# Routed rows added into token sums in DRAM, with one expert's two weight transfers announced apart, in a transformer block on one core

## What was changed

- Each scattered row carries five more numbers: its token's row number, its two experts and their two weights. Rows of `xs_d` grow from 512 to 517 floats. Slots that no token takes carry row numbers behind the tokens' and the expert number -1.
- `y_d`, the gathers and the weighting at the end are gone. The weight of each row is applied where VectorE copies a block's result out of PSUM, and GpSimd adds the 128 rows to `acc_d` in DRAM with an indirect DMA that accumulates; each of these waits until the one ahead of it has landed. `acc_d` starts with the sums and the shared experts' results, the residual divided by gb beforehand. At the end `acc_d` is loaded, multiplied by gb and stored.
- The weight transfers of the block loop move from GpSimd's queue to SyncE's, and `w1` and `w2` are announced each with a semaphore of its own; the loads of a block's rows move from SyncE's queue to GpSimd's.
- For batches 1 to 3 the output products of the first two token tiles are made for three of four hidden slices first, and the last slice after it. The update of a tile's sum is one operation of VectorE where it was two.

```diff
         self.h2_d = d("h2_d", [B * S, D], F32)
-        self.xs_d = d("xs_d", [NBLK * PB, D], F32)
-        self.y_d = d("y_d", [NBLK * PB, D], F32)
+        self.xs_d = d("xs_d", [NBLK * PB, RW], F32)
+        self.acc_d = d("acc_d", [B * S + NBLK * PB, D], F32)
...
+                if v < 5:
+                    sp.dma_start(K.mod_d[:, v * D:(v + 1) * D], W.mrow[:, v % 2]).then_inc(mod_out[v % 2], 16)
+                else:
+                    sp.dma_start(K.mod_d[:, 0:D], W.mrow[:, v % 2]).then_inc(mod_out[v % 2], 16)
+                    sp.dma_start(K.mod_d[:, v * D:(v + 1) * D], W.msgn[:, :]).then_inc(mod_out[v % 2], 16)
...
+                if v == 5:
+                    ch.after(nc.vector.reciprocal(W.msgn[:, :], m))
...
+        self.chain.after(nc.gpsimd.memset(self.h_w[:, :, D + 1:D + 3], -1.0))
+        pool.wait_ge(self.named, 16 * TB)
+        for t in range(TB):
+            self.chain.after(nc.gpsimd.tensor_scalar(self.h_w[:, t, D:D + 1], self.h_w[:, t, D:D + 1], float(B * S + t * P),
+                                                     None, ALU.add))
...
+        tiles(x, x, row(3), ALU.mult, ch.sem)
...
+                    if r:
+                        pool.wait_ge(N.xs_zero, 16 * (r // TB))
+                        N.chain.after(nc.gpsimd.tensor_scalar(N.h_w[:, :, D:D + 1], N.h_w[:, :, D:D + 1], float(TB * P), None, ALU.add))
+                    pool.dma_start(K.xs_d[r * P:(r + n) * P].rearrange("(t p) n -> p t n", p=P), N.h_w[:, 0:n]).then_inc(N.xs_zero, 16)
...
                 def keep(b):
                     sp.wait_ge(base_ok, b * TB + TB)
-                    sp.dma_start(K.sum_d[b].rearrange("t p n -> p t n"), bt[:, :, :]).then_inc(bt_out, 16)
...
+                sp.dma_start(K.acc_d[LAST * S:B * S].rearrange("(t p) n -> p t n", p=P), N.x[:, :, :]).then_inc(last_out, 16)
...
-                weights(ring1[:, 2], None, 2, pre_in[2], None)
+                weights(ring1[:, 2], None, 2, pre1_in[2], None)
+                sp.wait_ge(xs_out[LAST], 16 * TB * TOP)
                 for b in range(B):
-                    sp.wait_ge(xs_out[b], 16 * TB * TOP)
-                sp.wait_ge(tab_ok, 1)
-                load_x(0, 0)
-                load_x(1, 1)
-                sp.wait_ge(bs_ok, 1)
-                load_x(2, 2)
-                load_x(3, 3)
-                for b in range(B):
-                    sp.dma_start(gb4[:, b], K.mod_d[b:b + 1, 5 * D:6 * D].broadcast_to([P, D])).then_inc(g4_in, 16)
+                    sp.dma_start(gb4[:, b], K.mod_d[b:b + 1, 0:D].broadcast_to([P, D])).then_inc(g4_in, 16)
                 sp.wait_ge(sh_o, LAST * TB)
                 for e in (1, 2):
-                    weights(None, ring2[:, e], e, None, pre_in[e])
-
-                def store(k, v):
-                    sp.wait_ge(yo_ok, k + 1)
-                    sp.dma_start(K.y_d[bass.ds(k * PB, PB), :], yo[:, v]).then_inc(y_out[v], 16)
-
-                def step(j, u):
-                    k = j * XS + u
-                    if left(j, u, XS):
-                        sp.wait_ge(tr, k + 1)
-                        load_x(k + XS, u)
-                    if past(j, u, 1):
-                        store(k - 1, (u + 1) % 2)
-
-                blocks(sp, step)
-
-                def load_sum(b):
-                    sp.dma_start(total[b][:, :, :], K.sum_d[b].rearrange("t p n -> p t n")).then_inc(s_in[b], 16)
-
-                store(NBLK - 1, (NBLK - 1) % 2)
-                sp.wait_ge(tr, NBLK)
-                load_sum(0)
+                    weights(None, ring2[:, e], e, None, pre2_in[e])
+                sp.wait_ge(pre1_in[0], 16)
+                sp.sem_inc(landed1, 1)
+                sp.wait_ge(pre2_in[0], 16)
+                sp.sem_inc(landed2, 1)
+                keep(2)
+                for e in range(1, RS):
+                    sp.wait_ge(pre1_in[e], 16)
+                    sp.sem_inc(landed1, 1)
+                    sp.wait_ge(pre2_in[e], 16)
+                    sp.sem_inc(landed2, 1)
+                sp.wait_ge(tab_ok, 1)
+                sp.sem_inc(step_p, 1)
+
+                def expert(e, i, s):
+
+                    sp.wait_ge(oo, sp.value_load(lead[0:1, bass.ds(e - 2, 1)], min_val=1, max_val=NBLK))
+                    sp.sem_inc(step_p, 1)
+                    sp.dma_start(ring1[:, s].rearrange("p c s n -> p (c s n)").bitcast(F32),
+                                 K.w1s_d[bass.ds(e, 1)].rearrange("a p c s n -> (a p) (c s n)")).then_inc(rw1_in[s], 16)
+                    sp.dma_start(ring2[:, s].rearrange("p f s n -> p (f s n)").bitcast(F32),
+                                 K.w2s_d[bass.ds(e, 1)].rearrange("a p f s n -> (a p) (f s n)")).then_inc(rw2_in[s], 16)
+                    sp.wait_ge(rw1_in[s], i * 16)
+                    sp.sem_inc(landed1, 1)
+                    sp.wait_ge(rw2_in[s], i * 16)
+                    sp.sem_inc(landed2, 1)
+
+                with sp.Fori(1, E // RS) as i:
+                    for s in range(RS):
+                        expert(i * RS + s, i, s)
+                for e in range(E // RS * RS, E):
+                    expert(e, e // RS, e % RS)
+
                 for v in range(2):
-                    sp.wait_ge(y_out[v], 16 * ((NBLK - v + 1) // 2) + 16)
-                sp.wait_ge(r_in[turns[AHEAD - 1]], 32)
-                load_sum(1)
+                    sp.wait_ge(y_out[v], 16 * ((NBLK - v + 1) // 2))
+                for b in range(B):
+                    sp.dma_start(got[:, b * TB:(b + 1) * TB] if b < LAST else N.x[:, :, :], K.acc_d[b * S:(b + 1) * S].rearrange("(t p) n -> p t n", p=P)
+                                 ).then_inc(a_in[b], 16)
                 for i, t in enumerate(turns):
                     sp.wait_ge(o_ok, i + 1)
-                    sp.dma_start(K.out[t // TB, (t % TB) * P:(t % TB + 1) * P, :], at[:, i % NA]).then_inc(o_out[i % NA], 16)
-                for i in range(NA):
-                    sp.wait_ge(o_out[i], 16 * (NT // NA))
+                    sp.dma_start(K.out[t // TB, (t % TB) * P:(t % TB + 1) * P, :], done(t)).then_inc(o_out, 16)
+                sp.wait_ge(o_out, 16 * NT)
 
             @block.gpsimd
             def _(pool):
...
+                    pool.wait_ge(xs_out[b], 16 * TB * TOP)
                 pool.wait_ge(tab_ok, 1)
 
-                def expert(e, i, s):
-
-                    pool.wait_ge(oo, pool.value_load(lead[0:1, bass.ds(e - 2, 1)], min_val=1, max_val=NBLK))
-                    pool.sem_inc(step_p, 1)
-                    pool.dma_start(ring1[:, s].rearrange("p c s n -> p (c s n)").bitcast(F32),
-                                   K.w1s_d[bass.ds(e, 1)].rearrange("a p c s n -> (a p) (c s n)")).then_inc(rw_in[s], 16)
-                    pool.dma_start(ring2[:, s].rearrange("p f s n -> p (f s n)").bitcast(F32),
-                                   K.w2s_d[bass.ds(e, 1)].rearrange("a p f s n -> (a p) (f s n)")).then_inc(rw_in[s], 16)
-                    pool.wait_ge(rw_in[s], i * 32)
-                    pool.sem_inc(landed, 1)
-
-                with pool.Fori(1, E // RS) as i:
-                    for s in range(RS):
-                        expert(i * RS + s, i, s)
-                for e in range(E // RS * RS, E):
-                    expert(e, e // RS, e % RS)
-
-                for v in range(2):
-                    pool.wait_ge(y_out[v], 16 * ((NBLK - v + 1) // 2) + 16)
-                for i, t in enumerate(turns):
-                    n = i % (RS * XS)
-                    if i >= RS * XS:
-                        pool.wait_ge(o_ok, i - RS * XS + 1)
-                    if i >= AHEAD:
-                        pool.wait_ge(r_in[turns[i - AHEAD]], 32)
-                    for k in range(TOP):
-                        pool.indirect_dma_start(out=got[:, n * TOP + k], out_offset=None, in_=K.y_d,
-                                                in_offset=bass.IndirectOffsetOnAxis(ap=pos[:, k, t:t + 1], axis=0)
-                                                ).then_inc(r_in[t], 16)
+                def load_x(k, u):
+                    pool.dma_start(xg[:, u], K.xs_d[bass.ds(k * PB, PB), :]).then_inc(x_in[u], 16)
+
+                def place(v, u):
+                    pool.indirect_dma_start(out=K.acc_d, out_offset=bass.IndirectOffsetOnAxis(ap=dest[:, u:u + 1], axis=0),
+                                            in_=yo[:, v], in_offset=None, compute_op=ALU.add).then_inc(y_out[v], 16)
+
+                load_x(0, 0)
+                load_x(1, 1)
+                pool.wait_ge(bs_ok, 1)
+                load_x(2, 2)
+                load_x(3, 3)
+                pool.wait_ge(last_out, 16)
+                pool.wait_ge(bt_out, 16 * LAST)
+
+                def step(j, u):
+                    k = j * XS + u
+                    if left(j, u, XS):
+                        pool.wait_ge(meta_ok, k + 1)
+                        pool.sem_inc(step_q, 1)
+                        load_x(k + XS, u)
+                    if past(j, u, 1):
+                        pool.wait_ge(yo_ok, k)
```

(194 more changed lines are left out.)

68 lines of the change are left out of this document (26 added, 42 removed).

## What the kernel has to compute

```python
def _experts_all(x, g, gb, w1, b1, w2, b2):
    y = jax.nn.gelu(jnp.einsum('bsd,edf->bsef', x, g) + gb, approximate=False)
    y = y * (jnp.einsum('bsd,edf->bsef', x, w1) + b1)
    return jnp.einsum('bsef,efd->bsed', y, w2) + b2

aff = jax.nn.sigmoid(jnp.einsum('bsd,de->bse', x, wa))
topk_p, topk_i = jax.lax.top_k(aff, K)                       # K = 2 of E = 16
topk_p = topk_p / jnp.sum(topk_p, axis=-1, keepdims=True)
combine = jnp.sum(jax.nn.one_hot(topk_i, E, dtype=x.dtype) * topk_p[..., None], axis=2)
routed = jnp.einsum('bsed,bse->bsd', _experts_all(x, rg, rgb, rw1, rb1, rw2, rb2), combine)
shared = jnp.sum(_experts_all(x, sg, sgb, sw1, sb1, sw2, sb2), axis=2)
return x + shared + routed        # and then: x1 + gb * this, gb kept at least 0.25 from zero
```

## The kernel as it stood

| what | value |
|---|---|
| time, median of 3 runs | 1444.2 us (1442.79 to 1448.61) |
| the profiled execution | 1446.76 us, its span 1445.1 us |
| TensorE busy | 1355.2 us, 94% of the span |
| VectorE, ScalarE, GpSimd busy | 58%, 46%, 27% |
| granted TensorE clock, mean | 0.982 of full speed |
| DMA queues, share of 16 engines | hardware 59.3%, software 17.7% |
| weight transfers of the block loop (`s_ring<-w1s_d`), 13 of 2,048 KB | 9.2 us from issue to landing |

### Profiler output for the unedited kernel

How to read it: one execution, slowest core, us unless ns; L and a number is a source line. 1 busy time by engine, 2 the same in 40 slices (tenths; PEclk the granted TensorE clock), 3 DMA queues, 4 the chain that set the end, 5 groups by cost and what they waited for, 6 DMA issues and landing times. The chain is left out here.

```text
span 1445.1 us, 23314 instructions
## 1 busy us (share of the span) xinstructions
PE 1355.2 (94%) x7060; PEld 1139.1 (79%) x7060; DVE 833.7 (58%) x1710; ACT 671.1 (46%) x1551; POOL 385.4 (27%) x309
## 2 busy tenths in 40 slices
PE   6899987999999999999999999997999999998993
PEld 3666776888888888888888888886877787887872
DVE  5787744656666666656766666663463443343448
ACT  3333426666666566666667656662312232222322
POOL 0343462100003090030830305504635000000035
PEclk9999999999999999999999999997999999999997
DMA  9999867999887668776899766846459588888248
GB/s 292 378 380 343 317 251 244 355 322 310 293 318 252 222 225 313 238 279 227 278 356 347 245 203 225 296 178 233 164 179 342 180 335 305 330 291 329 98 153 284
DMA packets 172842, 394.21 MB, mean 273 GB/s; under 512 B 23848, under 2 KB 81260, under 8 KB 160736
## 3 DMA queue, kind: packets, MB, share of 16 engines
q1 hardware_dynamic: 155520, 297.04, 59.3%
q0 software_dynamic: 17248, 96.22, 17.7%
HBM read 245.84 MB, written 146.83 MB: 272 GB/s over the span
## 5 line engine op out<-in xcount | busy, mean ns | idle before, releaser
L1112 ACT ACTIVATE a_pr<-a_pr,a_stat 128x128 f32<-128x128 f32 (+3 forms) x256 | 141.9, 555 | 114.6 <-DVE a_stat L1185 114.3
L1282 PEld LDWEIGHTS a_psY<-a_pT,a_cv 128*128 128x128 f32 x768 | 124.6, 189 | 15.6 <-issue 2.1
L1282 PE MATMUL a_psY<-a_pT,a_cv 128*128 128x256 f32 (+2 forms) x768 | 135.0, 324 | 1.9 <-DVE a_pT L1204 1.9
L1185 DVE CUSTOM_DVE_ANT_0 a_pr<-a_psS,f_mask 128x128 f32<-128x128 f32 (+3 forms) x256 | 114.4, 485 | 29.3 <-PE a_psS L1270 28.7
L1118 ACT ACTIVATE a_pr<-a_pr,a_stat 128x128 f32<-128x128 f32 (+3 forms) x256 | 122.1, 549 | 0.0
L1128 ACT ACTIVATE a_oT<-a_psY 128x512 fp32r<-128x512 f32 x64 | 38.2, 597 | 153.7 <-PE a_psY L1282 153.7
L102 PE MATMUL a_psX<-a_hT,a_wqk 128*128 128x512 f32 (+1 forms) x256 | 101.1, 395 | 7.7 <-issue 3.9
L1215 DVE TENSOR_TENSOR n_acc<-a_psZ,n_acc 128x512 f32<-128x512 f32 x125 | 86.3, 690 | 34.7 <-PE a_psZ L104 33.1
L1199 DVE TENSOR_TENSOR a_oT<-a_psY,a_oT 128x512 fp32r<-128x512 f32 x64 | 44.2, 691 | 107.3 <-ACT a_oT L1128 107.3
L103 PE MATMUL a_psX<-a_hT,a_wqk 128*128 128x512 f32 (+1 forms) x256 | 101.3, 396 | 0.0
L104 PE MATMUL a_psX<-a_hT,a_wqk 128*128 128x512 f32 (+1 forms) x256 | 101.2, 395 | 0.0
(11 more groups left out here) (311 smaller groups left out, 3428.9 us busy)
## 6 DMA issues: line engine op xcount, KB each, us to landing
w1s_d<-a_ws SPq DMA_DIRECT2D x72, 512.0 KB, 3.5
a_wqk<-wqk_d SPq DMA_DIRECT2D x64, 512.0 KB, 5.0
a_mh<-mhl_d SPq DMA_DIRECT2D x32, 1024.0 KB, 6.5
s_ring<-w1s_d POOLq DMA_DIRECT2D x13, 2048.0 KB, 9.2
w2s_d<-a_ws SPq DMA_DIRECT2D x72, 256.0 KB, 4.5
qpe_d<-p_qs SPq DMA_DIRECT2D x16, 1024.0 KB, 4.9
a_rw<-in_L_ffn_rw SPq DMA_DIRECT2D x128, 128.0 KB, 3.6
a_qpe<-qpe_d SPq DMA_DIRECT2D x64, 256.0 KB, 3.3
```

The lines of the kernel that those rows point to most:

```text
L1112: nc.scalar.activation(pr[i], pr[i], ACT.Exp, bias=nmax[:, i:i + 1], scale=-1.0, accum_out=rsum[:, i:i + 1]).then_inc(ex, 1)
L1185: nc.vector.tensor_tensor_reduce(out=pr[i], in0=score[i][:, 0:w], in1=mask[:, S - w:S], scale=-1.0, scalar=3e38, op0=ALU.add, op1=ALU.min, ...
L1282: m = nc.tensor.matmul(psY[:, q0:S], cv[:, j, cs], pT[:, ps, o:o + w], start=n == 0, stop=n == 11)
```

## On the chip

Slower: a run takes 4.6% more time than it did.

The changed kernel takes 1513.9 us (median of 10 runs, 1509.89 to 1518.84) where the kernel before took 1448.0 us (10 runs, 1442.79 to 1450.98). The ratio is 1.046, 95% interval 1.044 to 1.048: about 66 us slower. The profiled execution has a span of 1513.3 us against 1445.1 us.

What follows compares the result with a forecast made beforehand. The prediction took TensorE, at work nearly all the time, to bound the block loop and the gathers to set the end. It summed 1444 - 20 - 4 - 3 + 6 = 1423 and predicted 1424 us, range 1405 to 1444.

Steps and rivals of the forecast that it cites:

- The accumulating transfers, with longer labels and new waits: Block loop: adds move more per row and each waits for the one ahead; with labels and waits, 6 us lost.
- its strongest way to slower: Block loop: adds take 6 us to land under weight transfers, some 35 loaded blocks 0.8 us longer each; about 1455 us.
- The end comes 20 us sooner without the gathers: Behind the block loop: gathers set the end; without them the span ends near 1425 where it was 1445, 20 us less.
- The new order of output products: Ahead of output products: two pauses of 2.33 and 2.28 us should mostly go, 4 us less.
- Weights announced apart: Block loop, a block's first product: may win part of the 7.6 us of waits for weights, say 3.

## Review

### Why the prediction was wrong

The main cause: the adds into the sums in DRAM form a chain, because each waits for the landing of the one ahead, and that chain's turn is longer than a block. A turn, from one add's start to the next, took 5.7 us, and 11.4 us for the 13 adds that met a weight transfer, where the blocks followed each other every 5.2 us in the stretch read from the trace before, and every 5.4 us over the whole loop. The 13 long turns cost 74 us (13 times 11.4 less 5.7) and the short excess of all 46 another 14 us (46 times 5.7 less 5.4), 88 us in sum; the loop grew by 81 us, from 249.2 to 330.3. Three kernels show that each link is needed. With the adds spread over two DRAM tensors, so that neighbours need not wait for each other (the second is left out of the output), the kernel took 1444.2 us; with the same chain of plain indirect writes in place of adds 1450.6 us; with the chain of adds but only 128 KB in each weight transfer, the rest of the weights left out, 1444.6 us; all against 1513.9 us. With plain unchained stores in place of the adds it took 1429.2 us, so the chained adds cost 85 us. Weights' bytes left out, what remains of that is 15 us: the long turns made most of the cost.

How the chain reached TensorE: VectorE's copy of a block's result waits for the add that last used its buffer (181.3 us in all), VectorE's next work for TensorE comes behind that copy in its program, and TensorE waited 51.8 us for it. With pauses of up to 7.0 us the granted clock of 60 us stretches in the loop was 0.86 to 0.90 on average, a mix of the two levels of 2.4 and 1.2 GHz, where it was 0.97 to 1.00 before. Over the span TensorE's idle time grew by 38 us (89.9 to 128.2) and its busy time by 30 us (1355.2 to 1385.1) for the same 7060 products. The Trainium skill, in TensorE: Matmul & The Clock Gate, Part 1, says that the clock gate is set by how busy TensorE has been of late; these rows agree: the clock was 0.86 in a stretch with 45.7 us of work in 60 and 1.00 in the one before the change with 57.2. Cut finer in the changed kernel, it was 0.78 where TensorE worked 14.3 of 18 us (1370 to 1388) and 1.00 where it worked 19.8 of 20 (1410 to 1430).

Step by step; the first sentence of each point is what the prediction had:

- The accumulating transfers, with longer labels and new waits, cost 6 us. This step failed: the chained adds alone cost 85 us, 79 more. It held the adds against one number, 3.6 us from issue to landing, the median of all plain stores of the loop. That median mixes two kinds: from 1150 to 1324 us, while weights were coming in, the stores of the kernel before took 6.7 us in the median and up to 10.2 us, and behind that 2.0 us. Two buffers and no chain hid them there: VectorE waited 3.6 us for them in all. Chained, an add must show its whole time, and it also needs 1.6 us of GpSimd against 1.0 us for a plain indirect write. The prediction named the chain as its strongest way to slower, but with 0.8 us lost in each of some 35 blocks and 1455 us, since it used 6 us for every add where 13 had turns of nearly twice that, 11.4 us.
- The end comes 20 us sooner without the gathers. Nearly right: from the last block's output products to the end it took 57.2 us before and 40.8 us after (39.1 us with plain stores). So 16 to 18 us were won.
- The new order of output products wins 4 us. Wrong. The pauses of 2.33 and 2.28 us did go, but a wait of 6.2 us came ahead of the third tile of batch 1. Its row names VectorE's sum of the first tile, and VectorE had itself waited 5.3 us there for a scatter of rows to land, because the labels of batch 0 go into a buffer that this scatter reads. Those two waits are read from the trace; no run took them apart. The first block's output product came 3.5 us later after the change, and 8.3 us later with plain stores (1147.0 against 1138.7), of which 1.6 us were there already at the expert stage's first products (996.4 against 994.8).
- Weights announced apart win 3 us. About right with plain stores: TensorE waited 3.2 us for weights where it had waited 7.6 us, and the loop took 243.2 us instead of 249.2 us. The weights had also moved to SyncE's queue, and no run parted the two. In the changed kernel the waits for weights were 9.9 us, two of them, of the output products.

The Trainium skill, in DMA: Bandwidth & Descriptors, under Rules for kernel authors, says that an accumulating DMA beside another access of the same bytes can lose an addition, and that one has to wait for the earlier one's semaphore. By that rule an add has to wait only for adds of the same rows. A token goes to two different experts, so two blocks of one expert share no row and blocks of different experts may: the change, which lets every add wait for the one ahead, waits more often than the rule asks. No run here tried fewer waits in one tensor, and the 13 long turns, one beside each expert's weights, might stay.

Where the time of a long turn goes: for 4.6 us after an add's issue (1289.91 us) GpSimd's queue moved no packet and SyncE's, with the weights, 103, where an add with no weights beside it had its first packets after some 2 us. What held it there stays open. Then, from 1295.5 to 1298.5 us, GpSimd's queue, with the add and the load of rows behind it, moved 97 packets and SyncE's 104. The Trainium skill, in DMA: Bandwidth & Descriptors, Queues, rings and completion order, says that each DMA engine takes turns between its queues, a packet at a time. The trace agrees for the second part, with 97 packets beside 104; the 4.6 us without one do not look like turns. Another queue was no way around the weights in either order: adds on GpSimd's queue landed after up to 11.6 us beside weights on SyncE's, and before the change stores on SyncE's queue after up to 10.2 us beside weights on GpSimd's.

### What to carry to other kernels

A transfer that nobody waits for can stay hidden, as the stores did before the change (3.6 us of waits for 47 of them). In a chain where each waits for the last one's landing, it costs its whole time from issue to landing, plus what passes until the next one is issued: here 4.9 us in the median and some 0.8 us. Before chaining, read that time from the stretch where the other traffic runs, with its median and its longest, not from the whole loop, and hold it against the time of one step. If it is longer than the step, use several targets so that several are in flight, here worth 70 us of 85 before the second target's sums are added in, or leave the rows apart and combine them at the end, as the kernel before did in 1448.0 us.

### What the runs showed of the hardware that was not expected

- An add of 128 rows of 2 KB into DRAM took 1.60 us of GpSimd and landed 4.9 us after its issue in the median, 4.4 at least; a plain indirect write of the same rows took 1.00 us and landed after 3.0 us.
- Beside a weight transfer of 3 MB the turn of an add was 11.4 us and that of a plain indirect write mostly 8.6 to 10.5 us, although the bytes written are 0.26 MB. With 0.25 MB in place of the 3 MB the turn of an add stayed at 5.7 us.
- An add issued beside the weights, at 1289.91 us, had no packet moved for 4.6 us, and then its queue and the weights' queue moved 97 and 104 packets in 3 us.
- A chain of short transfers left the DMA engines at 217 to 231 GB/s in the loop, where the kernel before moved 312 to 317 GB/s in the same stretches: the chain was slow without using up the bandwidth.
